# A rebuilt prologue: half loads, zero products first, and another order in VectorE's queue

### What is the reference?

```python
# x: (8, 1024, 512); E = 1024, 16 states, convolution of 4 taps, F = 2048
x_proj, z = split(x @ W_in + b_in)                  # two of (8, 1024, 1024)
x_conv = causal_depthwise_conv(x_proj, conv_w) + conv_b
for t in range(1024):                               # a true recurrence
    h = tanh(x_conv[:, t] @ A + h)                  # (8, 16)
    y[:, t] = h @ C.T + Dp * x_conv[:, t]
x = layernorm(x + (sigmoid(z) * y) @ W_out + b_out)
h = layernorm(x) * ln_gamma + ln_beta
w1, w2 = dequant(fc1_q, fc1_scales), dequant(fc2_q, fc2_scales)
x = layernorm(x + x + 0.5 * (silu(h @ w1 + fc1_bias) @ w2 + fc2_bias))
```

### Which lines change?

The first chunk's x and the first 1 MB piece of `W_in` are loaded in halves, x and weights in alternation, each with its own semaphore; the parameters come third in the queue and no longer first. The first half piece of weights (256 columns) is split by `split_first` as soon as it is there, and the low halves of x are made two before and two behind it. The halves go through `x1b`, as the piece did before, and the other pieces' semaphores count one less. TensorE first multiplies zeroed tiles 22 times, into a bank that is overwritten later. Further on, `u_select(1)` moves ahead of all output products of chunk 0, ScalarE does 2 steps of the recurrence instead of 4 before the next high half of y, two of VectorE's four conversions of integer weights move to the end of its prologue, and the low halves of the next x move from the sixth to the seventh place of the gate loop.

```diff
--- before.py
+++ after.py
@@ -231,7 +231,10 @@
         s_setup = sem("setup_done")
         s_pool0 = sem("pool_setup")
         s_ct = sem("ct_step")
-        s_xfirst = [sem(f"xT_loaded{c}") for c in range(2)]
+        s_xfirst = [[sem(f"xT_loaded{c}{half}") for half in range(2)] for c in range(2)]
+        s_w0 = [sem(f"first_weights_loaded{half}") for half in range(2)]
+        s_w0_hi = sem("first_weights_hi")
+        s_w0_lo = sem("first_weights_lo")
         s_xraw = sem("xT_loaded")
         s_xhi = sem("xT_hi")
         s_xlo = sem("xT_lo")
@@ -294,6 +297,8 @@
         stage = [x1b[:, :, :].rearrange("p a b -> p (a b)"), ffn_tmp[:, :, :].rearrange("p a b -> p (a b)")]
         ct_raw = f_ring[0:3 * NS, 0:2, :, :].rearrange("p a b c -> p (a b c)").bitcast(F32)
         x_first = [xr, zT]
+        w_first = [x1b[:, 2 * half:2 * half + 2, :].rearrange("p a b -> p (a b)").rearrange("p (a b) -> p a b", a=KD)
+                   for half in range(2)]
         th_nT = nT[:, :, :, :].rearrange("p a b c -> p (a b c)").bitcast(F32)
         th_first = [th_nT[:, e * TOK:(e + 1) * TOK] if e < KD else zT[:, e - KD, :] for e in range(KE)]
 
@@ -356,6 +361,7 @@
         N_FLOAT = 6
         HI_ACT = (2, 3, 4)
         Q_POOL = 4
+        WARM = 22
 
         def stage_src(kind, n):
             if kind == "win_x":
@@ -407,8 +413,10 @@
                     sp.wait_ge(s_wq_dve, n - 2 - N_FLOAT - Q_POOL + 1)
                 elif n >= N_FLOAT + 2:
                     sp.wait_ge(s_wq, n - 2 - N_FLOAT + 1)
-                elif n >= 2:
-                    sp.wait_ge(s_wconv, n - 2 + 1)
+                elif n == 2:
+                    sp.wait_ge(s_w0_lo, 2)
+                elif n > 2:
+                    sp.wait_ge(s_wconv, n - 2)
                 dst = stage[n % 2]
                 if n >= N_FLOAT:
                     dst = dst.bitcast(I32)
@@ -417,16 +425,22 @@
                     dst = dst.rearrange("p (a b) -> p a b", a=src.shape[1])
                 sp.dma_start(dst, src).then_inc(s_stage[n % 2], 16)
 
-            def load_first(c):
-                for half in range(2):
-                    k = slice(2 * half, 2 * half + 2)
-                    sp.dma_start(x_first[c][:, k, :], xT_d[c][:, k, :]).then_inc(s_xfirst[c], 16)
-
+            def load_first(c, half):
+                k = slice(2 * half, 2 * half + 2)
+                sp.dma_start(x_first[c][:, k, :], xT_d[c][:, k, :]).then_inc(s_xfirst[c][half], 16)
+
+            def load_first_weights(half):
+                w = slice(half * 2 * P, (half + 1) * 2 * P)
+                sp.dma_start(w_first[half], win_d[:, :, w]).then_inc(s_w0[half], 16)
+
+            load_first(0, 0)
+            load_first_weights(0)
             sp.dma_start(par[:, :], par_d).then_inc(s_par, 16)
-            load_first(0)
-            load_piece(0)
+            load_first(0, 1)
+            load_first_weights(1)
             load_piece(1)
-            load_first(1)
+            for half in range(2):
+                load_first(1, half)
             for dst, src in ((a_sb[:, :, :], a_d), (selu[:, :], selu_d), (selh[:, :, :, :], selh_d),
                              (ct_raw, ct_d), (ident[:, :], ident_d), (bout[:, :], bout_d)):
                 sp.dma_start(dst, src).then_inc(s_const, 16)
@@ -470,11 +484,11 @@
                 nc.scalar.activation(xT_ring[:, slot, 0, k, :], xT_raw[:, k % 2, :], ACT.Copy).then_inc(s_xhi, 1)
 
             def x_hi_first(c, k):
-                act.wait_ge(s_xfirst[c], 32)
+                act.wait_ge(s_xfirst[c][k // 2], 16)
                 nc.scalar.activation(xT_ring[:, c, 0, k, :], x_first[c][:, k, :], ACT.Copy).then_inc(s_xhi, 1)
 
             def piece_hi(n):
-                act.wait_ge(s_stage[n % 2], 16 * (n // 2 + 1))
+                act.wait_ge(s_stage[n % 2], 16 * ((n + 1) // 2))
                 hi, lo, raw = piece_parts(n)
                 nc.scalar.activation(hi, raw, ACT.Copy, scale=W_SCALE).then_inc(s_wact_hi, 1)
 
@@ -732,7 +746,7 @@
                 carry(1)
                 y_hi(0, 0)
                 u_evac(1, work[2])
-                counts = (4, 4, 4, 8, 8, 8, CHAIN_B - 36)
+                counts = (2, 4, 4, 8, 8, 8, CHAIN_B - 34)
                 for n in range(7):
                     for t in range(sum(counts[:n]), sum(counts[:n + 1])):
                         h_step(1, t)
@@ -780,13 +794,13 @@
 
             def split_piece(n):
 
-                dve.wait_ge(s_stage[n % 2], 16 * (n // 2 + 1))
+                dve.wait_ge(s_stage[n % 2], 16 * ((n + 1) // 2))
                 hi, lo, raw = piece_parts(n)
                 if n in HI_ACT:
                     dve.wait_ge(s_wact_hi, HI_ACT.index(n) + 1)
                 else:
                     nc.vector.tensor_scalar(hi, raw, W_SCALE, None, ALU.mult).then_inc(s_wconv_hi, 1)
-                    dve.wait_ge(s_wconv_hi, n + 1 - sum(q < n for q in HI_ACT))
+                    dve.wait_ge(s_wconv_hi, n - sum(q < n for q in HI_ACT))
                 nc.vector.scalar_tensor_tensor(lo, raw, W_SCALE, hi, ALU.mult, ALU.subtract)\
                     .then_inc(s_wconv, 1)
 
@@ -795,9 +809,17 @@
                 nc.vector.tensor_tensor(xT_ring[:, slot, 1, k, :], xT_raw[:, k % 2, :], xT_ring[:, slot, 0, k, :],
                                         ALU.subtract).then_inc(s_xlo, 1)
 
+            def split_first(half):
+                w = slice(half * 2 * P, (half + 1) * 2 * P)
+                dve.wait_ge(s_w0[half], 16)
+                nc.vector.tensor_scalar(win[:, 0, :, w], w_first[half], W_SCALE, None, ALU.mult).then_inc(s_w0_hi, 1)
+                dve.wait_ge(s_w0_hi, half + 1)
+                nc.vector.scalar_tensor_tensor(win[:, 1, :, w], w_first[half], W_SCALE, win[:, 0, :, w],
+                                               ALU.mult, ALU.subtract).then_inc(s_w0_lo, 1)
+
             def ffn_weights(n):
 
-                dve.wait_ge(s_stage[n % 2], 16 * (n // 2 + 1))
+                dve.wait_ge(s_stage[n % 2], 16 * ((n + 1) // 2))
                 dst, raw = q_parts(n)
                 nc.vector.tensor_scalar(dst, raw, -128.0, 1.0, ALU.add, ALU.mult).then_inc(s_wq_dve, 1)
 
@@ -1016,10 +1038,13 @@
                         conv_step(c, pair, j, i)
 
             def first_rounds():
+                x_lo_first(0, 0)
+                x_lo_first(0, 1)
+                split_first(0)
+                x_lo_first(0, 2)
+                x_lo_first(0, 3)
                 setup()
-                for k in range(KD):
-                    x_lo_first(0, k)
-                split_piece(0)
+                split_first(1)
                 split_piece(1)
                 conv_pair(0, 0)
                 split_piece(2)
@@ -1046,14 +1071,16 @@
                     if e >= GATE_POOL:
                         gate(0, e, th_first[e])
                         y_hi(0, e)
-                    if e in (1, 3, 5, 6):
-                        ffn_weights(N_FLOAT + Q_POOL + (1, 3, 5, 6).index(e))
-                    if e == 5:
+                    if e in (1, 3):
+                        ffn_weights(N_FLOAT + Q_POOL + e // 2)
+                    if e == 6:
                         x_lo(2, 0, 0)
                         x_lo(2, 0, 1)
                 keep_tail(1, 0)
                 x_lo(2, 0, 2)
                 x_lo(2, 0, 3)
+                for n in range(2):
+                    ffn_weights(N_FLOAT + Q_POOL + 2 + n)
 
             first_rounds()
             rounds(body)
@@ -1099,7 +1126,7 @@
 
             def ffn_weights(n):
 
-                pool.wait_ge(s_stage[n % 2], 16 * (n // 2 + 1))
+                pool.wait_ge(s_stage[n % 2], 16 * ((n + 1) // 2))
                 dst, raw = q_parts(n)
                 nc.gpsimd.tensor_scalar(dst, raw, -128.0, 1.0, ALU.add, ALU.mult).then_inc(s_wq, 1)
 
@@ -1423,11 +1450,16 @@
                     products(R, STEPS - 1, i)
 
             def first_rounds():
+                pe.wait_ge(s_pool0, 3)
+                for n in range(WARM):
+                    nc.tensor.matmul(acc_bank[0][:, :], ct3[:, 0:P], h3[:, :], start=True, stop=True)
                 for e in range(KE):
-                    if e % 4 == 0:
-                        pe.wait_ge(s_wconv, e // 4 + 1)
+                    if e in (0, 2):
+                        pe.wait_ge(s_w0_lo, e // 2 + 1)
+                    if e == 4:
+                        pe.wait_ge(s_wconv, 1)
                     x_proj_first(0, e)
-                pe.wait_ge(s_wconv, 3)
+                pe.wait_ge(s_wconv, 2)
                 for e in range(3):
                     z_proj_first(e)
                 pe.wait_ge(s_const, 16 * 7)
@@ -1436,7 +1468,7 @@
                 u_select(0, work[1], None)
                 for e in range(KE):
                     x_proj_first(1, e)
-                pe.wait_ge(s_wconv, 4)
+                pe.wait_ge(s_wconv, 3)
                 z_proj_first(4)
                 z_proj_first(5)
                 z_proj_first(6)
@@ -1447,14 +1479,13 @@
                 for e in range(3):
```

(5 more changed lines are left out.)

### What does the profiler show before the change?

One profiled execution on the slowest core, in us unless ns is written; L12 is line 12 of the kernel. 1 busy time (PEld: TensorE's weight loads), 2 busy tenths in 40 slices (PEclk: granted clock), 3 DMA queues, 4 the chain that ended last, 5 costly groups with the idle time before them and its releaser, 6 DMA issues.

```text
span 2181.0 us, 32111 instructions
## 1 busy us (share of the span) xinstructions
PE 2100.3 (96%) x10112; PEld 939.3 (43%) x10112; DVE 1779.3 (82%) x2801; ACT 1611.1 (74%) x3204; POOL 1200.9 (55%) x971
## 2 busy tenths in 40 slices
PE   7899999999999999999999999999999999989977
PEld 3344444444444444444444444444444444434422
DVE  7687887978879798887978879798887978876777
ACT  5667778787787777777787787777777777787565
POOL 0427566364764637556364764637556364764746
PEclk9999999999999999999999999999999999999988
DMA  6400001010010100001010010100001010000000
GB/s 213 145 11 11 30 20 40 1 49 11 21 39 1 49 11 30 30 20 39 1 49 11 20 39 1 49 10 30 30 20 39 1 49 11 20 20 20 20 20 20
DMA packets 14825, 68.15 MB, mean 31 GB/s; under 512 B 1936, under 2 KB 2576, under 8 KB 9408
## 3 DMA queue, kind: packets, MB, share of 16 engines
q1 hardware_dynamic: 14656, 66.10, 8.7%
HBM read 49.32 MB, written 16.78 MB: 30 GB/s over the span
## 4 chain that ended last, share of the span: by engine, by line
PE 77%; DVE 10%; issue 8%; ACT 2%; POOL 2%; DMA 1%; DVEq 0%; ACTq 0%; POOLq 0%; SPq 0%
PE work L1153 9%; PE work L1154 9%; PE work L1155 9%; PE work L1276 9%; PE work L1264 8%; PE work L1265 8%; PE work L1277 8%; PE acc L1153 4%; PE acc L1154 4%; PE acc L1155 4%; DVE ffn_tmp L894 3%; DVE xT_ring L795 2%; DVE zT L914 2%; PE acc L1212 1%; PE work L1225 1%
## 5 line engine op out<-in xcount | busy, mean ns | idle before, releaser
L894 DVE SCALAR_TENSOR_TENSOR ffn_tmp<-work,par,ffn_tmp 128x512 f32<-128x512 f32 x768 | 573.9, 747 | 181.0 <-PE work L1265 148.8
L1087 POOL TENSOR_TENSOR zT<-zT,tmp 128x512 f32<-128x512 f32 x416 | 553.6, 1339 | 143.2 <-ACT tmp L556 139.4
L1080 POOL TENSOR_TENSOR f_ring<-ffn_tmp,f_ring 128x512 f16<-128x512 f32 x256 | 296.5, 1158 | 465.0 <-ACT f_ring L541 464.9
L914 DVE SCALAR_TENSOR_TENSOR zT<-work,par,zT 128x512 f32<-128x512 f32 x544 | 403.9, 745 | 130.0 <-PE work L1277 128.2
L556 ACT ACTIVATE tmp<-work,par 128x512 f32<-128x512 f32 x416 | 284.2, 684 | 256.8 <-PE work L1277 256.2
L1276 PE MATMUL work<-f_ring,q 128*128 128x512 f16 x1024 | 389.7, 381 | 11.2 <-DVE zT L914 1.5
L1264 PE MATMUL work<-nT,q 128*128 128x512 f16 x1024 | 391.0, 382 | 9.0 <-ACT tmp L519 2.5
L1153 PE MATMUL work<-xT_ring,win 128*128 128x512 f16 x992 | 377.4, 380 | 17.3 <-DVE win L790 13.7
L1265 PE MATMUL work<-nT,q 128*128 128x512 f16 x1024 | 389.9, 381 | 0.0
L1277 PE MATMUL work<-f_ring,q 128*128 128x512 f16 x1024 | 388.1, 379 | 0.0
L1154 PE MATMUL work<-xT_ring,win 128*128 128x512 f16 x992 | 377.0, 380 | 0.0
(11 more groups left out here) (106 smaller groups left out, 2852.8 us busy)
## 6 DMA issues: line engine op xcount, KB each, us to landing
xr<-x_dram SPq DMA_DIRECT2D x16, 1024.0 KB, 4.8
out_dram<-x1b SPq DMA_DIRECT2D x15, 1024.0 KB, 3.8
conv_acc<-xT_dram SPq DMA_DIRECT2D x28, 512.0 KB, 3.8
x1b<-q_dram SPq DMA_DIRECT2D x4, 1024.0 KB, 4.8
ffn_tmp<-q_dram SPq DMA_DIRECT2D x4, 1024.0 KB, 5.0
x1b<-win_dram SPq DMA_DIRECT2D x2, 1024.0 KB, 7.6
ffn_tmp<-win_dram SPq DMA_DIRECT2D x2, 1024.0 KB, 8.1
xr<-xT_dram SPq DMA_DIRECT2D x2, 512.0 KB, 5.0
```

Of the source, the lines that this page charges most:

```text
L894: nc.vector.scalar_tensor_tensor(fa[:, s % 2, :], bank(c, "fc1", (s, g))[:, :], col(COL_S1 + KD * s + g), fa[:, s % 2, :], ALU.mult, ALU.a ...
L914: nc.vector.scalar_tensor_tensor(zT[:, m, :], src[:, :], scale, zT[:, m, :], ALU.mult, ALU.add).then_inc(s_zd, 1)
L1080: nc.gpsimd.tensor_tensor(f_ring[:, s % 3, 1, :], fs[:, s % 2, :], f_ring[:, s % 3, 0, :], ALU.subtract).then_inc(s_flo, 1)
L1087: nc.gpsimd.tensor_tensor(zT[:, m, :], zT[:, m, :], tmp[:, m - 2, :], ALU.add).then_inc(s_zp, 1)
```

### What were the times without the change?

| | before |
|---|---|
| time, median of 3 (lowest to highest) | 2183.0 us (2179.83 to 2183.14) |
| profiled execution, its time | 2182.82 us |
| profiled execution, its span | 2181.0 us |
| TensorE busy | 2100.3 us (96%) |
| VectorE busy | 1779.3 us (82%) |
| ScalarE busy | 1611.1 us (74%) |
| GpSimd busy | 1200.9 us (55%) |
| TensorE busy in the first ten tens of us (0 to 100) | 0, 6.32, 10.00, 10.00, 10.00, 10.00, 10.00, 10.00, 6.50, 6.75 us |
| TensorE busy in 100 to 110 and in 110 to 120 us | 10.00, 6.99 us |

### Faster or slower?

The kernel needs nearly the same time, 0.34% less.

| | before | after |
|---|---|---|
| time, median of 7 (lowest to highest) | 2183.0 us (2179.83 to 2185.02) | 2175.06 us (2171.57 to 2177.89) |
| ratio, 95% interval | | 0.9966 (0.9956 to 0.9975) |
| profiled execution: its time, its span | 2182.82, 2181.0 us | 2175.37, 2173.3 us |
| TensorE busy | 2100.3 us (96%) | 2103.5 us (97%) |
| VectorE busy | 1779.3 us | 1779.7 us |

The account below looks back on a forecast made before the run. The prediction took the steady rounds as a full TensorE queue that only moves as a block, so the change acts on the 124 us prologue alone. Terms of 4.5, 5.5 and about 3 us sum to 13 us: 2170 us, range 2164 to 2177.

Parts of the forecast that it names:

- the order in the last part: Last part of the prologue: u selection ahead of the first output products, 5.5 us; low halves and conversions later, about 3 us.
- the term of the start: Prologue start: first real product at 9 us instead of 13.68, at 0.22 us pace; counted as 4.5 us.
- the place of the second u selection: Prologue's last part: selection ahead of output products cuts ScalarE's 8.42 and GpSimd's 6.29 us waits; 5.5 us taken off.
- VectorE's two waits of 4.2 us in all: Prologue start: VectorE's waits for the first projections, 2.26 and 1.96 us, taken as its only lead to gain.
- VectorE's queue: Before the seventh gate: 3.32 us of low halves of x go behind it, two conversions to the end; about 3 us.
- the way to the other side: Door of the rounds: TensorE waits some 14 us for the last conversions, all is given back, time 2184 us.
- No term touches the rounds: Steady rounds after the 124 us prologue: a full TensorE queue that should only move as a block.

### Why was the prediction right, and which term was mis-sized?

The forecast was 2170 us, faster, out of three terms of 4.5, 5.5 and 3 us; measured were 2175.06 us, inside its range, a gain of 7.9 us in place of 13. The way and the mechanism of the larger terms, those of the order in the last part, were right; the term of the start was too large.

- **The main cause is the place of the second u selection**, the small product whose result ScalarE needs before it can go on with the recurrence and with the high halves of y behind it. With it alone moved ahead of the output products (and two steps of the recurrence in place of four before the next high half) the kernel took 2177.12 us against 2183.69 beside it, ratio 0.9970 of the whole change's 0.9966. Before, ScalarE waited 8.42 us for the selection, held GpSimd's next low half up by 6.29 us, and TensorE stood 3.25 us for that half and did its next output products at a granted clock of 0.50; after, ScalarE waits 1.48 us and GpSimd's wait is gone. The clock stayed at 1.00 there in the changed kernel, but with the selection alone moved it fell (0.57 over 4 us) and the low half still came 6.55 us earlier. The forecast gave this term 5.5 us. Between VectorE's first gate operation and GpSimd's second low half the changed kernel gains 6.3 us (7.55 less 1.24).
- **The start, forecast at 4.5 us, was the mis-sized term.** The step that failed was to take VectorE's two waits of 4.2 us in all as won for good. They did vanish, but one of 2.69 us came in their place: the third piece of weights was asked for at 13.37 us, only 0.28 us sooner than before, and behind seven constants, which now stood about 1 us later in the queue, it took 9.0 us to land in place of 7.6. VectorE came out of that wait 1.90 us ahead of the kernel before, and 1.24 us were left at its first gate operation (81.53 against 82.77): TensorE stood 3.34 us for the convolutions behind that piece, did the u products in 3.56 us in place of 1.92, at a granted clock of 0.53, and VectorE then waited for its late products. In an execution of the new start without the new order the clock did not fall there, and 2.91 us were left. With the constants' loads put behind that piece the same kernel took 2169.07 us (ratio 0.9941) and the first gate operation came at 76.94 us in place of 81.53, 5.8 us ahead of the kernel before: that load is what held the lead up, and with it out of the way the start passed its 4.5 us at that place. With the new start alone the kernel took 2181.04 us against 2183.69, a gain of 2.65 us whose interval goes from 0.2 to 4.6, so that its worth without the new order stays loosely known; what it adds to the new order, which alone has the ratio 0.9966 too, no time shows.
- **The zero products** were counted as part of the start. Without them the kernel took 2173.51 us (ratio 0.9959), not to be told from 2175.06 with them. They do bring the first real product at full pace, but the time so won is waited off before the u products: without them that wait was 0.90 us in place of 3.34.
- **VectorE's queue, forecast at about 3 us.** Up to the seventh low half of y it gave 3.5 us (11.10 less 7.55). Of the 11.10 us, 1.8 were lost at the door of the rounds (9.26 us there), where TensorE waits 2.20 us for the two conversions that now stand last. That is the wait which the forecast had named as the way to the other side, at 14 us. With the two conversions put ahead of the last low halves of x that wait vanished, but the time, 2173.43 us, cannot be told from 2175.06.
- **"No term touches the rounds"** held: the lead stays at 9.2 us up to 1887 us. Of it 1.5 us are missing at 2012 us. Between them TensorE waits for others, and its granted clock is 0.86 over 60 us (1941 to 2001) where it was 0.89 before (1950 to 2010). This is read from one execution of each kernel and was not tried apart.

TensorE's fall behind a wait agrees with the Trainium skill, "TensorE: Matmul & The Clock Gate", section "Loop structure matters more than you think", by which products behind a long wait run cold; here the u products behind 3.34 us of waiting took 3.56 us in place of 1.92. Behind 3.22 us in another execution of the same start they took 1.93 us, so that not every such wait costs the clock.

### What carries over to other kernels?

When work at the start is made earlier, follow each load that this work needs next: if it does not land earlier too, the lead turns into a wait one step later, and a wait can cost TensorE its clock besides. A small product that feeds a serial chain on another engine belongs ahead of the bulk products that nobody waits for yet. Work that only has to be done before some gate can go into a wait that its engine has anyway (1.3 us in the trace here, not resolved by time), after a look at what the other engines do at that moment.

### What did the runs show of the hardware that was not expected?

Waits of nearly the same length before the same u products cost TensorE its clock in two executions and not in a third, of kernels that are alike up to there: 3.34 us of waiting, then 3.56 us of products; 3.41 us, then 3.13 us (the kernel with the conversions put ahead); 3.22 us, then 1.93 us. The Trainium skill, "TensorE: Matmul & The Clock Gate", section "What's actually happening", says of the start of a kernel that the number of slow products varies from run to run; whether these three differ by such a variation or by the length of the wait is not shown.

The clock also fell without a long wait. Before the first output products TensorE stood 0.72 us ahead of the u selection and 0.8 to 0.9 us behind it in every kernel that has the selection in front. In three executions these products then came 0.43 us apart (granted 0.57 with the selection alone moved, 0.53 without the zero products and 0.53 with the third piece loaded first); in the other three, the changed kernel's among them, they came 0.22 us apart at 1.00. What decides between the two is not shown.

VectorE's second conversion of integers to f16 and GpSimd's subtraction took 2.18 us each when they met with the conversions put ahead (1.22 and 1.15 us in the changed kernel, where they did not meet), and two conversions and one subtraction took 3.32 us from the first start to the last end, near the 3.59 us of their sum: they ran nearly in turn and not side by side. The Trainium skill, "SBUF — State Buffer", section "Who interferes with whom", has it that a VectorE operation of this kind can hold the ports that it shares with GpSimd for the whole instruction, and a GpSimd operation likewise, while the other is blocked; the trace agrees.
